# The gated product y kept in PSUM, and the adds of the output first in VectorE's slot

**Profiler page.** The page is one execution under the profiler, slowest core; times in us unless marked ns, Lnnn a source line. Parts: engine busy times, 40 slices in busy tenths (PEclk is TensorE's granted clock), DMA queues, the critical chain, the costliest instruction groups (busy, mean ns, idle before and its releaser), DMA issues.

```text
span 2640.8 us, 71463 instructions
## 1 busy us (share of the span) xinstructions
PE 2452.9 (93%) x29120; PEld 2048.7 (78%) x29120; DVE 2042.2 (77%) x3293; ACT 1398.1 (53%) x2774; POOL 1900.3 (72%) x1831
## 2 busy tenths in 40 slices
PE   5584999999999999999999999999999989899998
PEld 4463888888888888888888888888887778788887
DVE  2676898989898989898989898989898768642221
ACT  2763565656565656565656565656564535432232
POOL 2287979797979797979797979797979891432322
PEclk9787999999999999999999999999999999999999
DMA  3232020202020202020202020202020202000000
GB/s 111 72 91 64 14 71 14 71 14 71 14 71 14 71 14 71 14 71 14 71 14 71 14 71 14 71 14 71 10 71 8 62 17 75 1 9 16 8 16 16
DMA packets 244637, 110.12 MB, mean 42 GB/s; under 512 B 220080, under 2 KB 233136, under 8 KB 239792
## 3 DMA queue, kind: packets, MB, share of 16 engines
q1 hardware_dynamic: 176608, 88.31, 12.6%
q10 hardware_dynamic: 67584, 17.05, 2.8%
q0 software_dynamic: 144, 0.52, 0.1%
HBM read 65.74 MB, written 40.11 MB: 40 GB/s over the span
## 4 chain that ended last, share of the span: by engine, by line
DVE 38%; issue 22%; PE 17%; POOL 14%; ACT 8%; DMA 1%; SPq 0%; POOLq 0%; ACTq 0%; DVEq 0%
DVE conv L1280 13%; DVE acc L1311 10%; DVE conv_half L1280 10%; ACT y_halves L1092 4%; DVE qkT L1305 4%; POOL solve L233 4%; POOL step_tmp L231 3%; PE psB L684 3%; POOL mixbuf L663 3%; PE psA L684 3%; PE psW L806 2%; PE psS L684 2%; PE psO L796 2%; POOL rstd L577 1%; PE psW L880 1%
## 5 line engine op out<-in xcount | busy, mean ns | idle before, releaser
L1280 DVE SCALAR_TENSOR_TENSOR conv<-psA,taps_v,conv 128x496 f32<-128x496 f32 (+2 forms) x768 | 548.1, 714 | 24.3 <-ACT conv L1063 6.3
L233 POOL TENSOR_TENSOR solve<-solve,step_tmp 128x62 f32<-128x62 f32 (+17 forms) x496 | 460.2, 928 | 38.9
L1280 DVE SCALAR_TENSOR_TENSOR conv_half<-psS,taps_qk,conv_half 128x496 f32<-128x496 f32 (+2 forms) x648 | 463.2, 715 | 15.2
L231 POOL TENSOR_TENSOR step_tmp<-solve 128x62 f32<-128x62 f32 (+17 forms) x496 | 438.5, 884 | 29.4
L1077 ACT ACTIVATE qkT<-conv_half 128x512 f32<-128x512 f32 x216 | 136.4, 632 | 600.2 <-DVE conv_half L1280 600.2
L577 POOL TENSOR_TENSOR rstd<-ms,half 128x4 f32<-128x4 f32 x256 | 259.8, 1015 | 267.6 <-ACT ms L1098 267.4
L1311 DVE SCALAR_TENSOR_TENSOR acc<-psW,rstd,acc 128x256 f32<-128x256 f32 x1024 | 422.5, 473 | 36.9 <-POOL rstd L577 32.5
L806 PE MATMUL psW<-wo_hi,y_halves 128*128 128x256 f32 x2048 | 399.1, 293 | 23.7 <-DVE acc L1311 13.4
L1317 DVE TENSOR_TENSOR y_halves<-qkT,y_halves 128x512 fp32r<-128x512 f32 x256 | 270.9, 1058 | 168.4 <-ACT y_halves L1092 168.3
L806 PEld LDWEIGHTS psW<-wo_hi,y_halves 128*128 128x128 f32 x2048 | 314.5, 190 | 30.0 <-DVE acc L1311 16.6
L796 PE MATMUL psO<-mixbuf,vtok 128*128 128x128 f32 x2048 | 297.2, 288 | 40.1 <-DMA mixbuf<-mix_d 33.8
(11 more groups left out here) (258 smaller groups left out, 5596.3 us busy)
## 6 DMA issues: line engine op xcount, KB each, us to landing
prods_d<-rows ACTq DMA_DIRECT2D x128, 130.0 KB, 3.0
solve<-prods_d SPq DMA_DIRECT2D x16, 1040.0 KB, 7.2
mix_d<-solve SPq DMA_DIRECT2D x16, 1024.0 KB, 4.8
mixbuf<-mix_d SPq DMA_DIRECT2D x128, 112.0 KB, 3.3
wvz_in<-in_w_vz SPq DMA_DIRECT2D x16, 516.0 KB, 4.0
wqk_in<-in_w_qk SPq DMA_DIRECT2D x16, 260.0 KB, 2.7
solve<-in_x SPq DMA_DIRECT2D x8, 512.0 KB, 4.6
wo_in<-in_w_o SPq DMA_DIRECT2D x16, 256.0 KB, 5.2
```

What stands on the lines that cost most here:

```text
L231: return (lambda: eng.tensor_tensor(tmp, dec[:, vs, 0:r, r].unsqueeze(3).broadcast_to([P, heads, r, n]), mix[:, vs, r, r:T].unsqueeze(2).b ...
L233: lambda: eng.tensor_tensor(rows_, rows_, tmp, ALU.subtract))
L1280: return dve.scalar_tensor_tensor(d, s, w[:, TAPS - 1 - j:TAPS - j], d, ALU.mult, ALU.add)
```

**Timings so far.**

| | us |
|---|---|
| median of 3 runs | 2643.01 |
| the profiled execution | 2642.55 |
| its span | 2640.8 |
| TensorE busy (matmul) | 2452.9 (93%) |
| VectorE busy | 2042.2 (77%) |
| GpSimd busy | 1900.3 (72%) |
| ScalarE busy | 1398.1 (53%) |

**Computes.**

```python
q, k, v = silu(conv(x @ W_qkv.T))          # causal convolution with 4 taps
o       = scan over time of the delta rule (q, k, v, beta, decay)
y       = o * silu(x @ W_z.T)              # the gated product
y       = y * rsqrt(mean(y * y, axis=-1) + 1e-6) * norm_w
out     = y @ W_out.T                      # summed over the 32 value heads
x       = x + out
```

**Change tried.**

`yT`, the gated product, was a quarter of the SBUF tile qkT; now it is the PSUM bank psO itself, so the multiplication writes over its own first operand. ScalarE's copy and square and VectorE's subtraction read it there. Hence the next mixing matmul into psO waits for `y_low` (the subtraction) instead of `y_ready`, and the subtraction waits for `y_sq` (after ScalarE's square) instead of `y_high`. In VectorE's slot `add_out` now stands before `y_rest` in every slot, as it already did in one slot of each period.

```diff
@@ buffers
-        yT = qkT[:, 1, 1, :]
...
         psQ = psS
+        yT = psO[:, :]
@@ TensorE
             def apply_mix(u, v, c):
                 pe.wait_ge(v_tok, u + 1 + 1)
-                pe.wait_ge(y_ready, u + 1)
+                pe.wait_ge(y_low, u + 1)
@@ VectorE
             def y_rest(u, par):
-                dve.wait_ge(y_high, u + 1)
+                dve.wait_ge(y_sq, u + 1)
                 dve.tensor_tensor(y_lo[par], yT, y_hi[par].bitcast(F32), ALU.subtract).then_inc(y_low, 1)
@@ VectorE, a slot
                     s, c, v = i * NU + j, j // 2, j % 2
-                    if j == EXP_SLOT + 1:
+                    if not (first and j < 2):
                         add_out(s - 2, v, (j - 2) % NU // 2 * QC)
                     if not (first and j == 0):
                         y_rest(s - 1, 1 - v)
-                    if j != EXP_SLOT + 1 and not (first and j < 2):
-                        add_out(s - 2, v, (j - 2) % NU // 2 * QC)
                     if not (last and j == NU - 1):
                         conv_v(s + 1, 1 - v)
```

**Outcome.** The edit saved 2.8% of the run time.

The changed kernel takes 2568.72 us (median of 4 runs, 2566.5 to 2570.48) against 2642.48 us (median of 4 runs of the kernel before beside it): ratio 0.972, 95% interval 0.9703 to 0.9737.

What follows compares the result with a forecast made beforehand. VectorE's order was taken to bound the q/k periods, with TensorE close behind: 131.9 us falls to 128.7 us, over thirteen and a half periods about 43 us, 2643 to 2600 us. Stated: 2602 us, range 2586 to 2626 us.

Steps and rivals of the forecast that it cites:

- VectorE's fixed order with its hole bounds the full periods: In periods still projecting q and k, VectorE's order is the limit: 8.24 us a slot, with a 0.7 us hole.
- the low half falls to about the product's 0.68 us: VectorE's low half of y, 1058 ns on the mean, takes about 0.68 us once its first operand is in PSUM.
- TensorE, close behind, caps the gain: VectorE would need about 7.1 us a slot, but TensorE's mean near 7.95 us keeps part of that from coming back.
- How much TensorE leaves: TensorE's mean slot near 7.95 us gives 127.2 us for 16 slots, 128.7 us a period with the allowance.
- slots held up by ScalarE's exponential and the weight splits: Allowance of 1.5 us a period for slots in which ScalarE's long exponential and the weight splits delay the others.
- the sum's 43 us: 3.2 us less in each of thirteen periods and half of the fourteenth: about 43 us, from 2643 to 2600 us.
- the last periods stay as they are: The last two periods and the feed-forward part are TensorE's and do not change.
- the adds might wait for GpSimd's root: Counter-case, thought unlikely: eight slots a period wait 1.5 us for GpSimd's reciprocal root, pushing TensorE back.
- The price of 2655 us: Kernel time of about 2655 us, the gain gone, if the adds' waits for GpSimd's root also push TensorE back.

**Why the prediction was right in direction and too small in size.**

The main cause of the measured 74 us: with the adds ahead of the low half, VectorE does 1.65 us of work while ScalarE makes y's high half and square, where it stood idle for 0.70 us before; that takes VectorE's slot below TensorE's, and the pace passes to TensorE. With the order changed alone and y left in SBUF the kernel took 2588.7 us, 54 of the 74 us; with y in PSUM and the old order it took 2641.5 us, nothing. The other 20 us appear only with both together. A full period below is one of the 12 periods behind the first that project q and k in all of their 16 slots.

- That VectorE's fixed order with its hole bounds the full periods: right. Its slot was 8.24 us on the mean, and the new order alone brought a full period from 131.9 to 127.5 us. It closed the hole by 0.56 us a slot and shortened the low half by 0.27 us, since that now met GpSimd's work less often. No run separates these two, but the hole alone would leave 7.68 us (an estimate), already below TensorE's slot.
- That the low half falls to about the product's 0.68 us once it reads PSUM: right, 0.681 us on the mean against 1.058 us.
- That TensorE, close behind, caps the gain: right. After the change it has 0.25 us without work in a stretch of 400 us; taking 0.4 us of work out of VectorE's slot changed nothing (2568.4 us), taking two of TensorE's matmuls out of each slot took 62 us off.
- How much TensorE leaves is the term that was mis-sized, and the step that failed. The forecast gave it 7.95 us a slot and added 1.5 us a period for slots held up by ScalarE's exponential and the weight splits: 128.7 us. Its own pace is 7.50 and 8.28 us in turn, 7.89 us, so 126.2 us for 16, and one pair of slots in each period is 0.4 us longer: 126.65 us. Of the 2.1 us between, 1.0 us came from rounding the one pair of slots that was read upwards (8.29 and 8.01 less 0.45 us of waiting give 7.93), and from not seeking out slots in which TensorE did not wait at all; the kernel before had 44 of 7.50 us and 10 of 8.28 us in its full periods. The other 1.1 us had no row behind it. Over 12 periods that is 25 of the 30 us that are missing between the sum's 43 us and the 73 us by which the span shrank. (The sum ends at 2600 us; 2602 us was stated.)
- That the last periods stay as they are: wrong. The two stretches in which the q/k work ends became 3.2 and 2.3 us shorter, where 1.6 us was forecast in all. With y in PSUM and the old order they became 7.8 us shorter together, and with the new order alone 1.5 us longer, so it is the PSUM operand that helps there and the new order that costs. After the change the adds wait 45.4 us there for GpSimd's root (27.6 us before), and TensorE waits 16.9 us for the low half behind them.
- That the adds might wait for GpSimd's root, which the forecast thought unlikely to hold TensorE back: they wait, 106.6 us in all (32.5 us before). The 49.8 us in the full periods cost nothing, since TensorE works there without a gap; nearly all the rest are the 45.4 us just named. The price of 2655 us does not come out of the forecast's own terms: eight waits of 1.5 us that also hold TensorE are 12 us on top of 128.7 us, 8.8 us more a period than before, and the kernel over 2750 us.
- What the last 20 us are. With the new order alone the waits for the root were 158.5 us, GpSimd led the chain of waits with 41%, and TensorE was held once in each period, for 8.91 us in place of 8.28 us. About 10 of the 20 us lie in the full periods, 7 us in the two stretches in which the q/k work ends, and the rest before. That they are GpSimd's relief is read from the traces: its heavy slot, the sixth of a period, takes 8.97 us with the new order alone, 8.55 us with both and 8.54 us with y in PSUM and the old order, and its busy time is 1892, 1830 and 1832 us. But the low half itself is also shorter on VectorE with both (0.681 against 0.833 us), and no run separates that from the relief.

**What to carry to other kernels.**

Where an engine with a fixed order waits for a short answer from another engine, put work that is ready into that hole; it is worth the hole only down to the next engine's own pace. Read that pace from slots in which the next engine waited for nothing, several of them, and leave out allowances for which no row stands. Moving an operand to PSUM did nothing alone, because its waits grew by as much as its work shrank (1.16 us in place of 0.70 us of waiting, 0.69 us in place of 1.06 us of work); with the new order beside it, it was worth 20 us, and GpSimd, which the new order had brought close to the limit, was relieved, from 1892 to 1830 us of busy time.

**What the runs showed of the hardware.**

A VectorE subtraction of 128x512 with both inputs in SBUF took from 0.68 to 2.6 us, depending on what GpSimd did. In the kernel before, 39 of the 256 low halves met no instruction of GpSimd, and none of these took more than 0.70 us; 150 of the other 217 took longer. Two of them in the timeline, with GpSimd's two instructions beside the first:

```profile
1307.22 3.84 POOL L497 TENSOR_TENSOR solve<-solve 128x1024 f32<-128x1024 f32 x2
...
1307.58 2.40 DVE L1317 TENSOR_TENSOR y_halves<-qkT,y_halves 128x512 fp32r<-128x512 f32 x1 [0.70 <-ACT y_halves L1092]
```

```profile
1309.52 1.55 POOL L497 TENSOR_TENSOR solve<-solve 128x512 f32<-128x512 f32 x1
```

```profile
1317.12 0.69 DVE L1317 TENSOR_TENSOR y_halves<-qkT,y_halves 128x512 fp32r<-128x512 f32 x1 [0.70 <-ACT y_halves L1092]
```

GpSimd's pair is one row of 3.84 us; its second instruction is shown again by itself and begins at 1309.52, so the first ends by then, and VectorE's ends at 1309.98, about 0.5 us later. In the second case GpSimd's long instruction began only at 1317.21, after VectorE's. It goes both ways: GpSimd's 128x440 subtraction that met the low half took 1.41 us (at 1209.74 in the kernel before), and the same one after the change took 1.07 us:

```profile
1297.40 1.07 POOL L233 TENSOR_TENSOR solve<-solve,step_tmp 128x440 f32<-128x440 f32 x1
```

With the first input in PSUM, the 256 low halves all took between 0.676 and 0.693 us. The Trainium skill, "SBUF — State Buffer", section "Who interferes with whom", says that a `tensor_tensor` with both inputs in SBUF contends with GpSimd's reads; the trace agrees (1.058 us on the mean with both in SBUF, 0.681 us with one).

In the run with y in PSUM alone the low half began only after ScalarE's square, 1.16 us of idle time instead of 0.70 us, since the changed kernel makes it wait for that: both engines read one PSUM bank. The Trainium skill, "PSUM — Partial Sum Buffer", section "PSUM bank collisions raise a hardware error", has it that two engines must not access one bank in the same quadrant of partitions at once, two readers included. No run here shows a collision.
